# The causal triangle of the attention scores, added by a masked product on TensorE in place of a select on GpSimd

**Profile.** The page is one execution under the profiler, slowest core; times in us unless marked ns, Lnnn a source line. Parts: engine busy times, 40 slices in busy tenths (PEclk is TensorE's granted clock), DMA queues, the critical chain, the costliest instruction groups (busy, mean ns, idle before and its releaser), DMA issues. The chain is left out here.

```text
span 2959.7 us, 84196 instructions
## 1 busy us (share of the span) xinstructions
PE 2717.6 (92%) x35982; PEld 1472.3 (50%) x35983; DVE 2033.1 (69%) x3869; ACT 1690.8 (57%) x3631; POOL 384.6 (13%) x535
## 2 busy tenths in 40 slices
PE   7899999997989999948999948899999999999987
PEld 4344555554534455435666523345544654644455
DVE  3599999983489988262222247799899799797133
ACT  2267778887236777811111121567777877878722
POOL 1300000003520111101222121100000000000120
PEclk8889999998989999969999977899999999999999
DMA  4510101001340330071000154400400220000100
GB/s 158 161 35 14 41 19 41 13 3 53 136 112 8 60 54 14 6 261 34 28 28 27 27 141 157 71 8 8 64 21 8 34 45 13 8 3 3 41 8 21
DMA packets 129929, 146.98 MB, mean 50 GB/s; under 512 B 15873, under 2 KB 109003, under 8 KB 129326
## 3 DMA queue, kind: packets, MB, share of 16 engines
q1 hardware_dynamic: 125790, 131.56, 17.2%
q0 software_dynamic: 3792, 10.36, 1.1%
HBM read 96.38 MB, written 44.90 MB: 48 GB/s over the span
## 5 line engine op out<-in xcount | busy, mean ns | idle before, releaser
L994 DVE TENSOR_REDUCE arena<-PS 128x1 f32<-128x512 f32 (+5 forms) x2976 | 1661.8, 629 | 131.2 <-PE PS L873 122.8
L967 ACT ACTIVATE arena<-PS 128x512 f32<-128x512 f32 (+4 forms) x2944 | 1427.3, 609 | 456.6 <-PE PS L873 445.9
L873 PE MATMUL PS<-arena 99*32 99x512 bf16 (+9 forms) x25216 | 1460.7, 358 | 43.6 <-issue 18.1
L873 PEld LDWEIGHTS PS<-arena 96*32 96x32 bf16 (+1 forms) x25216 | 735.5, 97 | 906.3 <-issue 220.1
L932 PE MATMUL PS<-arena 128*32 128x512 f32 (+4 forms) x5888 | 749.5, 568 | 4.5 <-POOL arena L1081 3.0
L932 PEld LDWEIGHTS PS<-arena 128*32 128x32 f32 (+1 forms) x5888 | 199.7, 111 | 81.8 <-POOL arena L1081 6.0
L1536 ACT ACTIVATE arena<-PS 128x352 f32<-128x352 f32 x78 | 36.2, 464 | 334.5 <-PE PS L1479 334.5
L1479 PE MATMUL PS<-arena 128*128 x624 | 203.0, 469 | 2.5 <-DVE arena L1686 2.5
L1694 DVE TENSOR_TENSOR arena<-PS,arena 128x352 f32<-128x352 f32 x78 | 40.9, 525 | 201.1 <-ACT arena L1536 201.1
L1081 POOL TENSOR_SCALAR_AFFINE_SELECT arena<-arena 128x512 f32<-128x512 f32 x128 | 81.1, 636 | 632.3 <-ACT arena L967 630.7
L1065 POOL CAST arena<-arena 128x16 bf16<-128x16 f32 x48 | 9.5, 197 | 1169.3 <-DVE arena L1009 1166.9
(11 more groups left out here) (154 smaller groups left out, 1503.1 us busy)
## 6 DMA issues: line engine op xcount, KB each, us to landing
arena<-q_parts SPq DMA_DIRECT2D x288, 64.0 KB, 2.4
arena<-k_parts_ctx SPq DMA_DIRECT2D x48, 200.1 KB, 6.8
q_parts<-arena SPq DMA_DIRECT2D x24, 384.0 KB, 3.2
arena<-k_parts_own SPq DMA_DIRECT2D x36, 256.0 KB, 7.4
v_own<-arena SPq DMA_DIRECT2D x32, 256.0 KB, 2.9
arena<-v_own SPq DMA_DIRECT2D x8, 1024.0 KB
v_ctx<-arena SPq DMA_DIRECT2D x24, 256.0 KB, 2.9
arena<-v_ctx SPq DMA_DIRECT2D x8, 768.0 KB
```

What stands on the lines that cost most here:

```text
L873: last = eng.matmul(dst[r:end], lhs[:, r:end], rhs, start=start, stop=stop)
L967: eng.activation(self.probs[count % self.DEEP][0:r, j, q0:QB], PS[0:r, bank, q0:QB], ACT.Exp, scale=SCALE).then_inc(self.probs_ready, 1)
L994: eng.tensor_reduce(self.peaks[n % 2][:, G * s + j:G * s + j + heads, c], PS[:, bank, 0:self.width(self.pieces[n % NB][k])].rearrange("p ( ...
```

**Starting point.**

| | before |
|---|---|
| median of three runs | 2953.81 us (2952.31 to 2954.2) |
| profiled execution, its own time | 2961.43 us |
| its span in the trace | 2959.7 us |
| TensorE matmul busy | 2717.6 us, 92% |
| VectorE busy | 2033.1 us, 69% |
| ScalarE busy | 1690.8 us, 57% |
| GpSimd busy | 384.6 us, 13% |
| mean granted TensorE clock | 0.944 of full |

**Task.**

```python
# second attention (own keys only)
scores = jnp.einsum('bhqd,bhkd->bhqk', q, k) * scale
causal = jnp.triu(jnp.ones((S, S), bool), k=1)
scores = jnp.where(causal, -jnp.inf, scores)
attn = jax.nn.softmax(scores, axis=-1)
out = jnp.einsum('bhqk,bhkd->bhqd', attn, v)
# third attention (context keys, then own keys)
mask = j_idx > i_idx + mem_len
dots = jnp.where(mask[None, None], -jnp.inf, dots)
attn = jax.nn.softmax(dots, axis=-1)
```

**Patch.** For a unit on the diagonal, each head's score product is left open in PSUM and a second product follows: the identity times a 128x128 bfloat16 triangle of 0 and -1e30, added to the 128 columns of the triangle before ScalarE reads them. The select on GpSimd and its semaphore are gone, and `attend` waits for the exponentials alone. The model that lays out the order has the new costs, so the order of steps may differ. `mask_kq` and `identity16` were already in the kernel.

```diff
@@ lay_out @@
-                        tensor += cell * (QB - q0) + 3
+                        tensor += cell * (QB - q0) + 3 + 56 * masked
...
-                            if masked:
-                                pool = max(pool, scalar + 150) + 1000
-                            ready[sn, su] = (pool if masked else scalar) + 150
+                            ready[sn, su] = scalar + 150
@@ score (TensorE) @@
-                    product(PS[0:r, bank, q0:QB], self.k[par][0:SCORE_ROWS, j, k0:k0 + r],
-                            self.q[b][0:SCORE_ROWS, j, q0:QB], start=True, stop=True).then_inc(self.scores_ready, 1)
+                    last = product(PS[0:r, bank, q0:QB], self.k[par][0:SCORE_ROWS, j, k0:k0 + r],
+                                   self.q[b][0:SCORE_ROWS, j, q0:QB], start=True, stop=not masked)
+                    if masked:
+
+                        last = product(PS[0:r, bank, q0:q0 + P], identity16[:], mask_kq[:], start=False, stop=True)
+                    last.then_inc(self.scores_ready, 1)
@@ attend (TensorE) @@
-                    if masked:
-                        eng.wait_ge(self.probs_masked, self.masked_before(n, u))
-                    else:
-                        eng.wait_ge(self.probs_ready, G * (count + 1))
+                    eng.wait_ge(self.probs_ready, G * (count + 1))
@@ pool (GpSimd) @@
-                fill = eng.to_reg(0.0)
...
-                def mask(n, u):
-
-                    count = self.count(n, u)
-                    _, _, _, q0, _ = self.units[n % NB][u]
-                    square = self.probs[count % self.DEEP][:, :, q0:q0 + P]
-                    eng.wait_ge(self.probs_ready, G * (count + 1))
-                    eng.affine_select(square, square, pattern=[[0, G], [1, P]], compare_op=ALU.is_ge, fill=fill, base=0,
-                                      channel_multiplier=-1).then_inc(self.probs_masked, 1)
...
-                    elif what == "score" and x[1] == G - 1 and self.units[n % NB][x[0]][4]:
-                        mask(n, x[0])
```

More of the change, by code:

```diff
@@ L677, in __init__ @@
                 self.probs_ready = sem(f"{name}_probs_ready")
-                self.probs_masked = sem(f"{name}_probs_masked")
                 self.probs_used = sem(f"{name}_probs_used")
@@ L850, in count @@
                 return sum(len(self.units[m % NB]) for m in range(n)) + u
-            def masked_before(self, n, u):
-                return sum(x[4] for m in range(n) for x in self.units[m % NB]) + sum(
-                    x[4] for x in self.units[n % NB][:u + 1])
             def attended_after(self, n):
@@ L907, in score @@
                     b, par = n % NB, n // NB % 2
-                    k0, r, _, q0, _ = self.units[b][u]
+                    k0, r, _, q0, masked = self.units[b][u]
                     if u == 0 and j == 0:
```

**Estimate beforehand.** The prediction took TensorE to bound both changed attention stages: 2953.8 + 28 for the products - 6 for the select's waits = 2976 us, lowered to 2974 us for slack in the second attention, with a range of 2959 to 2986 us.

**Effect.** Slower: a run takes 0.67% more time than it did.

The changed kernel takes 2973.88 us (median of four runs, 2970.68 to 2982.18) against 2954.01 us for the kernel before, run beside it (four runs, 2952.31 to 2957.13): a ratio of 1.0067, 95% interval 1.0052 to 1.0081, slower by 20 us. The profiled execution is the slowest of the four, 2982.18 us, with a span of 2980.4 us; that of the kernel before took 2961.43 us, also above its median. The mean granted clock is 0.944 in both profiles.

What follows compares the result with a forecast made beforehand.

Steps and rivals of the forecast that it cites:

- The main cause: Both attention stages the change touches: TensorE bounds them and the change adds work there; slower by over 0.2%, chance 0.85.
- VectorE, to which the forecast gave room: In the second and third attention: VectorE, like ScalarE and above all GpSimd, was said to have room.
- The price of a product: Masked products on TensorE in two attentions: 0.055 to 0.06 us each, 512 of them, 28 us more.
- What the select gives back: TensorE's matmuls and weight loads waiting for GpSimd's select, 3.0 and 6.0 us, partly overlapping: 3 to 9 us back, 6 middle.
- TensorE is full, with small slack: Second and third attention: matmuls nearly always busy; slack in the second may absorb a few of its 14 us.
- its way to the other side: New order closes most TensorE gaps in second and third attention, ending about 2950 us; faster by over 0.2%, chance 0.05.
- 28 - 6 - 2 = 20: Whole kernel: 28 us for products, less 6 for the select's waits, then slack taking 2976 to 2974 us.

**Why the prediction was right, and where its terms were off.**

The forecast was 2974 us (2959 to 2986), slower with a chance of 0.85; the kernel took 2973.88 us, 20 us over the kernel before. The main cause stands: the change moves the causal triangle from GpSimd, which has room, to TensorE, which bounds both stages, and TensorE's added time shows in the total as far as it finds no gap to hide in. In the trace the second attention grows by 10.0 us and the third by 10.4 us, and nothing else grows. With the products cut from 128 to 32 columns, and the same matmuls and weight loads, the kernel took 2963.7 us, no different from 2963.1 us with no product at all, while the full products bring it to 2974 to 2976 us; with each product made twice it took 2998.0 us (the kernel before took 2954 to 2960 us beside these). VectorE, to which the forecast gave room, had little: it was busy for 371 of 400 us in one stretch of the third attention, in both kernels. The change gives it no work.

**The price of a product, 0.055 to 0.06 us, 28 us for 512.** It was read from the distance between starts of a like product in the other pass, not from its length of 0.23 us, and the new products show the same distance (1121.50 to 1121.56). The Trainium skill, "TensorE: Matmul & The Clock Gate", section "Back-to-back issue gap", gives about 56 ns for an isolated matmul of 128 columns at full clock, and about 81 ns for each in a stream of weight loads and matmuls. This trace is such a stream and shows 55 to 60 ns for a group of four matmuls of 32 columns of weights each, so the first figure fits for the group, and the second doesn't hold here.

**What the select gives back, 3 to 9 us, 6 in the middle.** With the select and its wait left out of the kernel before, and nothing put in its place, the time fell by 0.21% (0.10 to 0.32%), 6.2 us. (The triangle that the pass for the row maxima adds was all zeros in that kernel; what this does by itself was not tried.) The forecast took the term from the 3.0 us of matmuls and 6.0 us of weight loads that waited for the select, which were the right rows, and not from the 81 us that GpSimd was busy.

**TensorE is full, with small slack, a few us in the second attention.** This is the term that was off in kind. On the order of steps of the kernel before, adding the products to the kernel without the select took it from 2953.9 to 2977.7 us, 23 us by the ratios (give or take 7), so a few us hidden, as forecast. On the changed kernel's own order the first set of products cost only 9 to 15 us (each give or take 6) of its 28, the second 20 to 25 us, and the products of 32 columns, about 15 us of TensorE's time, cost nothing that shows. By these figures that order has some 15 us of room without the products, though matmuls are busy for 966 of 985 us in its third attention. As the forecast had it, more of the room is in the second attention: in one pair of profiles the products lengthened it by 6.1 us for their 14, and the third by 11.8 us for their 14. Busy time can't show such room, because a gap shorter than a matmul's length disappears under the one before it. A small part of what looks like room may be clock: the mean granted clock was 0.9461 without the products, 0.9498 with each made twice, and among the runs of one kernel 0.001 more goes with 2.1 us less. The Trainium skill, "Perfetto Trace Analysis", section "Identifying the Most-Contended Engine", says that the busy share of matmuls is not a good measure of how close TensorE is to its limit, and to take the busy share of weight loads and the rate of arithmetic instead. The trace agrees on the first: matmuls are busy for 92% of the span both before and after. The share of weight loads rose from 50 to 52%, but no run here shows that it measures the room: with the products of 32 columns it was 51% against 49% without any, for the same total time. The forecast judged TensorE full by busy shares of 96 to 99%; its price of the products came from the time from start to start.

**The order of steps.** The forecast let a new order only help, as its way to the other side (about 2950 us). By itself it hurt: of two kernels with neither select nor product, the one on the new order took 2963.1 us and the one on the old 2953.9 us, 9 us more by the medians and 11 by the ratios (give or take 5), of which some 2 us go with a lower granted clock (0.9461 against 0.9471). With the products in, both orders come out alike: 2977.7 us on the old, 2973.9 and 2975.9 us on the new, with ratios of 1.0058 against 1.0067 and 1.0047. So the sum can be told in two ways. On the old order: 6 us back from the select, 23 us for the products, and about nothing for the order. On the new one: 6 us back, 11 us for an order laid out for products that aren't there yet, and 9 to 15 us for the products that fill its room, 14 to 20 us in all. The forecast's 28 - 6 - 2 = 20 is the first of the two, and it holds within the noise; that the forecast met the median to a fraction of a microsecond is chance, since the interval is 9 us wide and a second measurement of the changed kernel gave 14 us in place of 20.

Why the new order is worse by 9 to 11 us when it is empty isn't settled. In the profiles its second and third attention take 3.1 and 5.9 us more for the same instructions, some 3 us of the latter, an estimate, because TensorE was at the lower of its two clock levels for 65 us in place of 58.5, the rest in gaps under busy matmuls. Which bank or wait opens them was not tried.

**What to carry to other kernels.**

Moving work from an idle engine to the one that bounds the stage costs up to its start-to-start time on that engine, less what gaps can hide, and gives back only what that engine had waited for, not what the idle engine was busy. Take the price of a pipelined matmul from the distance between starts, and don't take a 98% busy row as proof that nothing can hide. Where a model lays out the order of steps, time the order apart from the work: here new costs in the model alone moved the time by about 10 us, half of what the whole change did.

**What the runs showed of the hardware.**

- A product issued as four matmuls of 32 columns of weights over 128 columns costs 0.06 us from start to start, with its four weight loads (1121.50 to 1121.56), where the row of the four shows a length of 0.23 to 0.28 us. Over 32 columns, a quarter, it still takes about 0.03 us, an estimate from starts: the time doesn't fall in proportion. The Trainium skill, "TensorE: Matmul & The Clock Gate", section "Back-to-back issue gap", puts a gap of 1 to 64 columns at about 60 cycles, 25 ns, for one matmul; the trace has about that for four together.
- 2048 more matmuls and as many weight loads, in 36,000, cost nothing measurable on the new order when they were short (2963.7 against 2963.1 us; ratios to the kernel before of 1.0014 and 1.0017, each give or take 0.0012), where about 15 us of room was free to take them.
- An engine whose row looks full can hide a certain amount and no more: on one order of steps, about 15 us of added TensorE time cost nothing that shows, 28 us cost 9 to 15, and 56 us cost 34 us, so 15, 13 to 19 and 22 us were hidden, each give or take 5 to 7.
- The granted clock was slightly higher with the most work on TensorE: 0.9461 in the mean of twelve runs without the products, 0.9498 in five runs with each made twice.
